# Attention with 16 heads: one normalising operation, and work moved between VectorE, ScalarE and GpSimd

**Profile.** How to read it: one execution, slowest core, us unless ns; L and a number is a source line. 1 busy time by engine, 2 the same in 40 slices (tenths; PEclk the granted TensorE clock), 3 DMA queues, 4 the chain that set the end, 5 groups by cost and what they waited for, 6 DMA issues and landing times. The chain is left out here.

```text
span 1530.0 us, 25722 instructions
## 1 busy us (share of the span) xinstructions
PE 1394.1 (91%) x7427; PEld 1069.0 (70%) x7427; DVE 990.1 (65%) x2233; ACT 660.4 (43%) x1776; POOL 450.8 (29%) x1081
## 2 busy tenths in 40 slices
PE   4789998799999999997898999999999999999979
PEld 4578887688888888886775655565556555655557
DVE  5545554588888888886256676767676767676311
ACT  2223332355555555555013454545445454545400
POOL 2231321445544455542011222222222223231100
PEclk9989999899999999999899999999999999999989
DMA  6634330110000100000100002010100010001000
GB/s 180 151 89 120 105 95 0 32 32 17 28 18 15 31 15 30 17 0 16 29 4 16 4 12 59 15 31 16 30 14 30 14 30 14 30 15 42 16 20 21
DMA packets 48612, 55.69 MB, mean 36 GB/s; under 512 B 17704, under 2 KB 43264, under 8 KB 48544
## 3 DMA queue, kind: packets, MB, share of 16 engines
q1 hardware_dynamic: 48544, 54.91, 12.9%
HBM read 53.32 MB, written 1.31 MB: 36 GB/s over the span
## 5 line engine op out<-in xcount | busy, mean ns | idle before, releaser
L1452 DVE TENSOR_REDUCE MN<-PS 128x1 f32<-128x512 f32 (+3 forms) x384 | 209.5, 553 | 138.2 <-PE PS L1236 92.1
L1663 ACT ACTIVATE PT<-PS 128x512 f32<-128x512 f32 (+3 forms) x384 | 185.6, 490 | 256.9 <-PE PS L1219 253.7
L1255 PE MATMUL PS<-PT,V 128*65 128x512 f32 (+3 forms) x768 | 290.4, 487 | 5.0 <-ACT ROWS L1673 2.9
L1217 PE MATMUL PS<-QH,KHL 128*128 128x512 f32 (+3 forms) x384 | 202.8, 528 | 0.0
L1794 POOL TENSOR_SCALAR_AFFINE_SELECT PT<-PT 128x128 f32<-128x128 f32 x256 | 86.5, 345 | 357.6 <-ACT PT L1663 357.0
L1255 PEld LDWEIGHTS PS<-PT,V 128*65 128x65 f32 x768 | 95.1, 139 | 81.1 <-issue 53.0
L1233 PE MATMUL PS<-KHL,QH 128*128 128x512 f32 (+3 forms) x384 | 136.2, 356 | 5.0 <-DVE MN L1452 4.7
L901 ACT ACTIVATE PB<-PS,MX 128x256 f32<-128x256 f32 x128 | 60.9, 476 | 183.2 <-DVE MX L824 183.2
L1219 PE MATMUL PS<-QL,KH 65*128 65x512 f32 (+3 forms) x384 | 133.5, 348 | 0.0
L1782 POOL TENSOR_TENSOR TMP<-RAW,T 128x160 f32<-128x160 f32 x128 | 67.4, 548 | 172.8 <-DVE RAW L1464 107.7
L606 DVE TENSOR_TENSOR BIG<-BIG 128x512 f32<-128x512 f32 x48 | 39.3, 818 | 99.6 <-ACT BIG L575 90.4
(11 more groups left out here) (238 smaller groups left out, 3411.3 us busy)
## 6 DMA issues: line engine op xcount, KB each, us to landing
WR<-in_w SPq DMA_DIRECT2D x24, 384.0 KB, 3.4
ROWS<-reciprocals SPq DMA_DIRECT2D x32, 256.0 KB, 3.4
BIG<-routing_weights SPq DMA_DIRECT2D x16, 384.0 KB, 5.5
BR<-in_b SPq DMA_DIRECT2D x24, 192.0 KB, 3.5
BIG<-routing_weights SPq DMA_DIRECT2D x16, 256.0 KB, 4.8
BIG<-in_gate_t SPq DMA_DIRECT2D x8, 384.0 KB, 5.4
BIG<-in_up_t SPq DMA_DIRECT2D x8, 384.0 KB, 6.0
BIG<-in_down_t SPq DMA_DIRECT2D x8, 384.0 KB, 6.4
```

The costliest lines, as they stand in the source:

```text
L1217: nc.tensor.matmul(bank, KHL[:, p, j * P:(j + 1) * P], QH[:, hh, first:first + w], start=True, stop=False)
L1255: ins = nc.tensor.matmul(PS[0:HD1 + 1, B_O, first - half * 512:512], V1[:, p, j, :], PT[:, at:at + w], start=(j == 0), stop=end)
L1452: v.tensor_reduce(dst, PS[:, B_M + c % 2, 0:w], AX, ALU.max, negate=True).then_inc(m_reduced, 1)
L1663: nc.scalar.activation(PT[:, at:at + w], PS[:, B_ST + c % 3, 0:w], ACT.Exp).then_inc(expd, 1)
```

**Timings so far.**

| what | value |
|---|---|
| median of three runs | 1531.14 us (1529.59 to 1531.78) |
| the profiled execution: its own time, and its span | 1531.76 us, 1530.0 us |
| busy in the whole span: PE, DVE, ACT, POOL | 91%, 65%, 43%, 29% |
| in 323 to 430 us (107 us of this stage): PE, DVE, ACT, POOL busy | 97.64, 91.08, 60.28, 52.31 us |
| lower weights on DVE (L794), mean of 13 | 1544 ns |
| copy of the context on DVE (L838) | 683 ns |
| upper weights (L879), one of two squares (L887) on ACT | 846, 631 ns |
| GpSimd for half a head, from the end of DVE L805 to the last product of `SW` | 479.89 to 487.51 us |
| reciprocal to reciprocal on DVE, for 8 tiles from 479.80 us | 2.65, 2.65, 3.07, 4.96, 2.57, 3.03, 3.40, 4.96 us |

**Computes.**

```python
q = apply_rope(rmsnorm(q, qn_w), pos)
cs = jnp.einsum('bhsd,bcd->bhsc', q, ck) * scale          # 64 compressed entries
cs = jnp.where(cmask, cs, -1000000000.0)
sink_s = jnp.einsum('bhsd,hd->bhs', q, sink_k) * scale
attn = jax.nn.softmax(jnp.concatenate([cs, sink_s[..., None]], axis=-1), axis=-1)
ctx_c = jnp.einsum('bhsc,bcd->bhsd', attn[..., :C], cv) + attn[..., C:] * sink_v[None, :, None, :]
lk = apply_rope(rmsnorm(lk, kn_w), pos)
ls = jnp.einsum('bhsd,bhtd->bhst', q, lk) * scale
lmask = (d >= 0) & (d <= WIN)                              # window of 128
lattn = jax.nn.softmax(jnp.where(lmask, ls, -1000000000.0), axis=-1)
ctx_l = jnp.einsum('bhst,bhtd->bhsd', lattn, lv)
merged = 0.5 * (ctx_c + ctx_l)
out = merged.transpose(0, 2, 1, 3).reshape(B, S, NH * HD) @ Wo + bo
```

**Modification.** The two `tensor_scalar` operations that multiply the probabilities by the reciprocal of their sum and by 0.5 become one `tensor_tensor` over 384 columns; for this `PB` is widened from 321 to 384 columns, zeroed once, and the reciprocals are written twice each. The factor 0.5 moves to the copy of the context, which moves from VectorE to ScalarE. The lower part of the weights is formed by GpSimd instead of VectorE. The rotation works on two tiles at a time, four times a head, instead of on four tiles twice. The sums of squares come one tile later, the upper weights two tiles earlier.

```diff
-        PB = sba("PB", [P, 2, WIDTH0])
+        PB = sba("PB", [P, 2, 3 * P])
@@ TensorE
                 def turn(h, t):
-                    pe.wait_ge(roped, 2 * h + (t // 4 + 1))
+                    pe.wait_ge(roped, T // 2 * h + t // 2 + 1)
@@ VectorE
-                def lower_weights(h, p):
-                    dve.wait_ge(w0_upper, h + 1)
-                    v.tensor_tensor(WRL[:, p], WR[:], WRH[:, p].bitcast(F32), ALU.subtract).then_inc(w0_split, 1)
-
-                def rope(h, p, f):
-                    n = 2 * h + f
-                    dve.wait_ge(swapped, n + 1)
-                    ge(dve, turned, T * (h - 1) + 4 * f + 4)
-                    tt = slice(4 * f, 4 * f + 4)
+                def rope(h, p, q):
+                    n = T // 2 * h + q
+                    dve.wait_ge(swapped, 2 * h + q // 2 + 1)
+                    ge(dve, turned, T * (h - 1) + 2 * q + 2)
+                    tt = slice(2 * q, 2 * q + 2)
                     v.tensor_tensor(ROT[:, tt, 0:256], RAW[:, p, tt, 0:256], C0T[:, tt, :],
                                     ALU.mult).then_inc(rope_link, 1)
                     dve.wait_ge(rope_link, n + 1)
                     r = ROT[:, tt, 0:256].rearrange("p t (a d) -> p t a d", a=2)[:, :, :, 0:ROPE0]
-                    v.tensor_tensor(r, r, SW[:].rearrange("p (t a d) -> p t a d", t=4, a=2),
-                                    ALU.add).then_inc(roped, 1)
+                    w = SW[:].rearrange("p (t a d) -> p t a d", t=4, a=2)[:, q % 2 * 2:q % 2 * 2 + 2]
+                    v.tensor_tensor(r, r, w, ALU.add).then_inc(roped, 1)
@@ normalise
-                    v.reciprocal(RS[:, s, :], LS[:, s, :]).then_inc(recip_link, 1)
+                    v.reciprocal(RS[:, s, :].rearrange("p (a b) -> p a b", a=2),
+                                 LS[:, s, :].unsqueeze(2).to_broadcast([P, 2, 2])).then_inc(recip_link, 1)
                     dve.wait_ge(recip_link, u + 1)
-                    v.tensor_scalar(PB[:, s, 0:2 * P], PB[:, s, 0:2 * P], RS[:, s, 0:1], 0.5, ALU.mult, ALU.mult)
-                    v.tensor_scalar(PB[:, s, 2 * P:WIDTH0], PB[:, s, 2 * P:WIDTH0], RS[:, s, 1:2], 0.5,
-                                    ALU.mult, ALU.mult).then_inc(p_ready, 1)
-
-                def copy_ctx(h, f):
-                    dve.wait_ge(ctx_done, T * h + 4 * f + 4)
-                    v.tensor_copy(CTXT[:, h, f * 512:(f + 1) * 512], PS[:, B_CTX + f, :]).then_inc(ctx_copied, 1)
+                    x = PB[:, s, :].rearrange("p (a n) -> p a n", a=3)
+                    v.tensor_tensor(x, x, RS[:, s, 0:3].unsqueeze(2).to_broadcast([P, 3, P]),
+                                    ALU.mult).then_inc(p_ready, 1)
@@ step of VectorE
-                        if t == 0 and real(i - 1, H0):
-                            rope(i - 1, 1 - p, 0)
-                        if t == 4 and real(i - 1, H0):
-                            rope(i - 1, 1 - p, 1)
+                        if t % 2 == 0 and real(i - 1, H0):
+                            rope(i - 1, 1 - p, t // 2)
...
-                        if t == 4 and real(i, H0):
+                        if t == 5 and real(i, H0):
                             square_sums(i, p, 0)
-                        if t == 6 and real(i + 1, H0):
-                            lower_weights(i + 1, 1 - p)
-                        if t == 0 and real(i - 1, H0):
+                        if t == 1 and real(i - 1, H0):
                             square_sums(i - 1, 1 - p, 1)
@@ ScalarE
+                def copy_ctx(h, f):
+                    act.wait_ge(ctx_done, T * h + 4 * f + 4)
+                    nc.scalar.activation(CTXT[:, bass.ds(h, 1), f * 512:(f + 1) * 512],
+                                         PS[:, B_CTX + f, :].unsqueeze(1), ACT.Copy, scale=0.5).then_inc(ctx_copied, 1)
@@ step of ScalarE, after copy_pt
+                        h, u = lagged(i, t, LAG_VALUES + 1)
+                        if u % 4 == 3 and real(h, H0):
+                            copy_ctx(h, u // 4)
                         if t == 3 and real(i, H0):
                             square(i, p, 0)
-                        if t == 4 and real(i + 1, H0):
+                        if t == 2 and real(i + 1, H0):
                             upper_weights(i + 1, 1 - p)
@@ GpSimd
-                    ge(pool, roped, n)
+                    ge(pool, roped, 2 * n)
...
+                def lower_weights(h, p):
+                    pool.wait_ge(w0_upper, h + 1)
+                    g.tensor_tensor(WRL[:, p], WR[:], WRH[:, p].bitcast(F32), ALU.subtract).then_inc(w0_split, 1)
@@ step of GpSimd
                         scale(i - 1, 1 - p, 1)
                     if real(i, H0):
                         sinks(i, p)
+                    if real(i + 1, H0):
+                        lower_weights(i + 1, 1 - p)
+                    if real(i, H0):
                         scale(i, p, 0)
+                g.memset(PB[:], 0.0).then_inc(pb_set, 1)
+                lower_weights(0, 0)
```

More of the change, by code:

```diff
@@ L657, in build @@
         LS = sba("LS", [P, 8, 2])
-        RS = sba("RS", [P, 8, 2])
+        RS = sba("RS", [P, 8, 4])
         SW = sba("SW", [P, 512])
-        PB = sba("PB", [P, 2, WIDTH0])
+        PB = sba("PB", [P, 2, 3 * P])
         PT0 = sba("PT0", [P, 2, 3 * P])
@@ L663, in build @@
         squared, summed, nrm_link, swapped = sem("squared0"), sem("summed0"), sem("norm0_link"), sem("swapped0")
-        sum_link = sem("sum0_link")
+        sum_link, pb_set = sem("sum0_link"), sem("pb0_set")
         rope_link, roped, turned, qkt_ready = sem("rope0_link"), sem("roped0"), sem("turned0"), sem("qkt_ready0")
@@ L853, in step @@
                             maxima(h, u)
-                        h, u = lagged(i, t, LAG_VALUES + 1)
-                        if u % 4 == 3 and real(h, H0):
-                            copy_ctx(h, u // 4)
-                        if t == 4 and real(i, H0):
+                        if t == 5 and real(i, H0):
                             square_sums(i, p, 0)
-                        if t == 6 and real(i + 1, H0):
-                            lower_weights(i + 1, 1 - p)
-                        if t == 0 and real(i - 1, H0):
+                        if t == 1 and real(i - 1, H0):
                             square_sums(i - 1, 1 - p, 1)
-                lower_weights(0, 0)
+                dve.wait_ge(pb_set, 1)
                 step(0, 0)
                 step(1, 1)
-                with dve.Fori(2, H0 - 3, 2) as i:
+                with dve.Fori(2, H0 - 1, 2) as i:
                     step(i, 0)
                     step(i + 1, 1)
-                step(H0 - 2, 0)
-                step(H0 - 1, 1)
                 step(H0, 0)
@@ L976, in step @@
                         sinks(i, p)
+                    if real(i + 1, H0):
+                        lower_weights(i + 1, 1 - p)
+                    if real(i, H0):
                         scale(i, p, 0)
+                g.memset(PB[:], 0.0).then_inc(pb_set, 1)
+                lower_weights(0, 0)
                 step(0, 0)
                 step(1, 1)
-                with pool.Fori(2, H0 - 1, 2) as i:
+                with pool.Fori(2, H0 - 3, 2) as i:
                     step(i, 0)
                     step(i + 1, 1)
+                step(H0 - 2, 0)
+                step(H0 - 1, 1)
                 step(H0, 0)
```

**Effect.** Change in run time: +3.7%.

The changed kernel takes 1587.57 us (1584.98 to 1589.98), the kernel before 1530.54 us in the same comparison: a ratio of 1.0372, 95% interval 1.0353 to 1.0391. It is 57 us slower, where 1524 us was predicted. The profiled execution took 1584.98 us, with a span of 1582.9 us.

A forecast was written before the change was run, and what follows sets the result against it. Bound in attention 0: a loop of VectorE and ScalarE, not TensorE. 0.4 + 1.2 - 0.4 - 0.5, less 0.1 to 0.3, is 0.5 us a head, 8 us over 16 heads: 1524 us, 8 in 10 between 1513 and 1533.

The forecast's parts named there:

- VectorE and ScalarE set the pace by a loop of maxima, exponentials and normalisation: Stage of attention 0: this loop, not TensorE's work, is the bound; VectorE work outside the 1.2 us hand-over costs full length.
- GpSimd's chain just meets the rotation: At the rotation that waits for it: GpSimd's chain of 7.6 us now just meets it, losing 0.1 to 0.3 us a head.
- strongest way to the other side: GpSimd's chain, started one tile later, ends late for both halves: 0.55 us each, 18 us, 1541 us; slower overall had chance 0.12.
- a tensor_tensor is free of GpSimd: Normalisation on VectorE: one tensor_tensor avoids the lengthening that tensor_scalars show while GpSimd works; 1.2 us a head saved.
- 0.05 us a tile more: Normalisation on VectorE: one tensor_tensor of 384 columns takes 0.56 us, the overlapped pair 0.52; 0.4 us a head lost.
- the lower weights on GpSimd save 0.4 us a head: Lower weights (1.54 us on VectorE) stick out of the hand-over gap by some 0.4 us a head, which is saved.
- the context's copy on VectorE was free: Context's copy (0.68 us, twice a head) lies inside VectorE's gap during the exponentials; taking it away gives nothing.
- the rotation in four parts costs 0.5 us a head: Rotation on VectorE: two more pairs of fixed cost, 0.25 us each, lose 0.5 us a head.

**Why the prediction was wrong.**

The kernel got 57 us slower because GpSimd's chain became what VectorE waits for. The sums of squares were put one tile later, so the chain (norms, scaling, swapped halves; once for each half of a head) begins later, while the rotations that need its result stay where they were. VectorE then waits 1.14 us at the first rotation of each of the 32 halves, 36 us. With the sums alone put back to their old tiles, the changed kernel took 1549.8 instead of 1587.6 us: 38 of the 57 us, and no wait of the rotation for GpSimd was left in the stretch of 323 to 680 us. With the lower weights put back on VectorE as well it took 1540.0 us, another 10; some 8 us belong to the rest of the change. With the sums alone moved in the kernel before, a wait of 0.97 us on average came up at the rotations and the kernel took 1585.4 instead of 1531.7 us. Some 31 of those 54 us are the wait, and about 17, by an estimate, the sums and the context's copy meeting in one gap, which the changed kernel does not have; the rest is open.

**That VectorE and ScalarE set the pace by a loop of maxima, exponentials and normalisation: right for the kernel before.** There VectorE waited for the exponentials alone (47.1 us in 323 to 680 us). After the change it still waits for them (66.2 us) and, newly, for GpSimd (26.1 us), so GpSimd's chain has joined the loop. TensorE followed.

**That GpSimd's chain just meets the rotation, at a cost of 0.1 to 0.3 us a head: wrong, and the step that turned the sign.** The wait was 1.14 us at each half, 2.3 a head. Most of it could be read before: VectorE reached the rotation 1.75 us after the chain's end (its lead), and the sums were moved by a light tile (one with no rotation, sums or weights) of some 2.6 us, so that even with the chain unchanged about 0.85 us a half is missing, 27 us in all. The prediction took one chain of 7.6 us for all, where the trace before has 7.5 and 8.2 us by turns, and took its length as fixed; it grew to between 8.6 and 8.8 us, which adds to the wait. The forecast's strongest way to the other side was this very mechanism, sized at 0.55 us a half and 1541 us: half of the wait that came.

**That a tensor_tensor is free of GpSimd, which was to save 1.2 us a head: wrong.** In the changed kernel the one operation took 602 ns on average against 560 alone, and 708 ns when it was the only change to the kernel before, which then took 1533.3 us against 1531.6. Those 148 ns on 8 tiles are 1.2 us a head, the very sum that was to be saved. Nor did only VectorE pay: GpSimd's small steps, about 200 ns each before, rose to as much as 368 ns. Which operations meet GpSimd shows in where their inputs lie: the bias, a tensor_tensor with one input in PSUM, kept its 549 ns, and the rotation's add with both inputs in SBUF took 1.91 us beside GpSimd's work. By the Trainium skill, page "SBUF — State Buffer", section "Who interferes with whom", a VectorE instruction with two SBUF inputs contends with a GpSimd instruction that reads SBUF. By the Trainium skill, page "SBUF — State Buffer", section "Summary: rules for kernel authors", the one of the two that issues second is blocked until the first has finished. The traces agree: 0.42 us became 1.91, and a GpSimd step of 0.20 us became 0.98 beside a subtraction of 0.94 us on VectorE. In the changed kernel, giving the two tensor_scalars back brought the chain from 8.7 to 8.2 us and the time from 1587.6 to 1568.3 us. Some 14 of these 19 us are the wait, 0.43 us less at each of the 32 halves. The rest fits the length of the operation, which the prediction put at 0.05 us a tile more, rightly: a light tile takes 2.63 us with the one operation and 2.58 with the two. In the kernel before, where the chain has a lead, the same exchange did not lengthen the stage: from its first to its last reciprocal it took 423.9 us against 425.5, partly because the lower weights met less of GpSimd's work. The whole kernel's 2 us more lie behind the stage and are not explained.

**That the lower weights on GpSimd save 0.4 us a head: wrong in sign.** What stuck out on VectorE was sized rightly, a tile of 3.03 us against 2.65. But of the 1.54 us some 0.6 were waiting for GpSimd: in three of the kernels tried the same subtraction took 0.95 us. On GpSimd it took 2.3 us and began exactly when the rotation had been released, so the rotation's add took 1.5 us longer once a head (1.91 instead of 0.42). With the sums early, taking the lower weights back to VectorE was worth 10 us (1549.8 to 1540.0). With the sums late it gave only 6 us (1587.6 to 1581.9), as the subtraction on VectorE then held up the chain: 9.8 us and a wait of 2.3 us at that half. These costs overlap, so they do not add up to 57 us one by one.

**That the context's copy on VectorE was free: right where it stood alone.** Before, the tile with the copy took 2.56 to 2.65 us, no longer than a light one. It was free only as long as nothing else used the gap: with the sums in the same tile, that tile took 3.69 us.

**That the rotation in four parts costs 0.5 us a head: fits on VectorE, not isolated, and not its whole price.** With sums and lower weights back, what remains of the change costs 8.4 us (1540.0 against 1531.6). The two extra pairs are 4 x (0.69 + 0.42) - 2 x (1.22 + 0.69) = 0.6 us a head of busy time, 10 us in all. What the prediction left out is the other side: two of the four parts now run beside GpSimd's chain. With the two tensor_scalars given back, the chain still took 8.1 to 8.2 us at both halves, where its undisturbed half took 7.5 before, and two of its steps took 0.54 and 0.38 us instead of 0.20 beside the rotation. With the sums late such 0.5 us a half are paid as waiting, by an estimate up to 16 us. No run has the rotation alone, so this share of the wait is argued and not shown, and the copy and the upper weights on ScalarE were not taken apart from it.

**What to carry to other kernels.**

Before moving the start of another engine's chain, read the lead: the time from the end of that chain to the instruction that needs it. What a move exceeds the lead by is paid at every turn (2.6 us against a lead of 1.75 gave a wait of 0.97), and every operation that holds the chain up, harmless before, is then paid as well. Work that is handed to an engine right behind a result that others wait for starts at the very moment when they start too: look at what runs beside it, on which memory, before counting its time as gone.

**What the runs showed of the hardware.**

A small GpSimd operation of 0.20 us on 8 columns is stretched to 0.4 to 1.0 us when a VectorE tensor_tensor with both inputs in SBUF runs beside it: 0.38 us beside an add of 0.42 us, 0.98 us beside a subtraction of 0.94 us. Beside the normalisation's two short tensor_scalars (0.35 and 0.25 us) the same steps took at most 0.30 us. Which of the two engines waits was seen both ways: VectorE's add took 1.91 us instead of 0.42 beside GpSimd's subtraction, and its tensor_scalar of 0.35 us took 0.94 us beside GpSimd's scaling.

The waits also touched TensorE's clock. TensorE's transposes of one rotated tile, after:

```profile
483.37 0.44 PE L718 MATMUL PS<-ID,ROT 128*128 128x128 f32 x2 [2.23 <-DVE ROT L814]
```

After these 2.23 us without work for TensorE, with the clock still granted in full, the stretch from 485 us is at the lower level, 1.2 GHz. Windows of the trace after: the window and its length, then busy time of PE, PEld, DVE, ACT and POOL, the granted share of the clock, and two columns of DMA:

```profile
480.00:483.00 3.00, 1.14 (x7) 0.81 (x5) 2.29 (x2) 0.00 (x0) 3.00 (x4) 1.00 0.00 0
483.00:485.00 2.00, 1.18 (x7) 0.97 (x7) 1.04 (x5) 1.19 (x7) 0.03 (x1) 1.00 0.23 44
485.00:488.00 3.00, 2.87 (x12) 2.90 (x13) 2.93 (x8) 1.82 (x8) 0.00 (x0) 0.50 0.27 102
```

Over 323 to 680 us the granted clock is 0.95 where it was 1.00. In every kernel whose rotation waits for GpSimd it is below full (0.93 to 0.98), and in every one without that wait it is 1.00. VectorE's bias, which needs TensorE's projection, stood idle for 0.4 us in all there, and the maxima, which need its scores, for none, so the clock added little to the loss itself.
